# One written order for attention's steps over all pairs, more buffers and fewer fillers, in a macaron layer on eight cores

## The diff under test

Each engine's list of steps with offsets becomes one written list over all eight pairs (`QO2.3` is step QO2 of pair 3), and each engine runs its steps in just that order. The raw vectors and the sums of squares get two buffers each, the values three. The fillers ahead of the first transposes, the first scores and the fourth scores are dropped, and the others become about half. The output is stored in two pieces from within the second feed-forward part. The lists are cut here.

```diff
-def ffn(nc, x, tiles, ident, tie, weights, loaded, pre, hb, zeroed=None, opening=None, bn=None, bn_next=None):
+def ffn(nc, x, tiles, ident, tie, weights, loaded, pre, hb, zeroed=None, opening=None, bn=None, bn_next=None, closing=None):
...
+        if closing:
+            @block.sync
+            def _(sp):
+                closing(sp, x_added)
...
-            keep_clock(nc, ident, ps[7][:, 0:P], 9 if opening else 5)
+            keep_clock(nc, ident, ps[7][:, 0:P], 5 if opening else 2)
...
-            keep_clock(nc, ident, ps[7][:, 0:P], 8 if opening else 4)
+            keep_clock(nc, ident, ps[7][:, 0:P], 4 if opening else 2)
...
-            keep_clock(nc, ident, ps[0][:, 0:P], 3)
+            keep_clock(nc, ident, ps[0][:, 0:P], 1)
...
-                keep_clock(nc, ident, ps[5][:, 0:P], 12)
+                keep_clock(nc, ident, ps[5][:, 0:P], 7)
...
-PE_STEPS = """
-    PV2@-1 S00/0,2 S20/6,1 T301/4 S21/0,5 Y/2,3@-1 QX1/4@+2 T311/1 T010/6 T000/5 QO3/0@+2 QO2/2@+2 T310/4 QO1/1@+2
-    C0/5@+1 QO0/6@+2 C1/2@+1 QX0/3@+2 C2/4@+1 T300/6 T100/1 T210/0 T211/3 T110/5 T200/2 T201/6 S30/1,4@+1 S10/5,3@+1
-    S31/2,0@+1 PV0 PV1 PV3
-ACT_STEPS = """
-    Tc301 EX01 EX00 EX10 QXc1@+2 EX21 QOc3@+2 QOc2@+2 EX20 Ch0@+1 QOc1@+2 QOc0@+2 Ch1@+1 QXc0@+2 Ch2@+1 Tc300 Tc100
-    Tc110 Tc211 Tc201 Tc210 NE EX30@+1 EX31@+1 EX11@+1 O
-DVE_STEPS = """
-    SM311 TR@-1 SM110 SM100 SM000 SM010 SM210 SM200 SM211 SM201 Yd0@-1 Tc311 Tc000 Tc010 Yd1@-1 Tc310 Cl0@+1 Cl1@+1
-    ND@+1 Cl2@+1 Tc200 RS@+2 SM300@+1 RM@+2 SM310@+1 SM301@+1
-POOL_STEPS = """
-    NP NA@+1 SQ2@+3 SQ0@+3 SQ1@+3 TS@+1 NW@+3 NM2@+3 NM0@+3 NM1@+3 NU@+3
...
+BANKS = """
+    C0/5 C1/2 C2/4 QO0/6 QO1/1 QO2/2 QO3/0 QX0/3 QX1/4 S00/0,2 S10/5,3 S20/6,1 S21/0,5 S30/1,4 S31/2,0 T000/5 T010/6
+    T100/1 T110/5 T200/2 T201/6 T210/0 T211/3 T300/6 T301/4 T310/4 T311/1 Y/2,3
...
+PE_ORDER = """
+    QO0.0 QO2.0 QO1.0 QO3.0 QX0.0 QX1.0 QO0.1 QX0.1 QO2.1 QO3.1 QO1.1 QX1.1 NV.0 QO2.2 QX1.2 C0.0 QX0.2 C1.0 C2.0
+    QO1.2 QO0.2 QO3.2 S10.0 S30.0 S31.0 QX0.3 S20.0 S00.0 QO0.3 T310.0 S21.0 T300.0 QO2.3 T311.0 T301.0 QO3.3 T000.0
+    C1.1 QO1.3 QX1.3 C0.1 PV3.0 T201.0 C2.1 T100.0 T210.0 T110.0 T200.0 T211.0 T010.0 S30.1 S10.1 S31.1 PV2.0 PV1.0
+    S20.1 S00.1 PV0.0 T301.1 QO0.4 S21.1 Y.0 QX1.4 T000.1 QO1.4 QO2.4 QO3.4 T010.1 C0.2 T310.1 C1.2 T311.1 QX0.4
...
+    T311.6 T310.6 S21.6 Y.5 T301.6 T300.6 T100.6 T000.6 T210.6 C2.7 C1.7 C0.7 T010.6 PV3.6 T211.6 T110.6 T200.6 T201.6
+    S30.7 S10.7 S31.7 S20.7 PV1.6 PV0.6 PV2.6 S00.7 T310.7 T300.7 T311.7 Y.6 S21.7 T301.7 T100.7 T010.7 T000.7 PV3.7
+    T110.7 T201.7 T210.7 T211.7 T200.7 PV0.7 PV1.7 PV2.7 Y.7
...
+ACT_ORDER = """
+    QOc0.0 QOc2.0 QOc1.0 QOc3.0 QXc0.0 QXc1.0 QOc0.1 QOc2.1 QOc1.1 QOc3.1 QXc1.1 QXc0.1 NV.0 QOc2.2 QXc1.2 Ch0.0 Ch1.0
+    Ch2.0 QXc0.2 QOc1.2 QOc0.2 QOc3.2 EX11.0 EX31.0 EX30.0 QOc0.3 EX00.0 EX10.0 QXc0.3 QOc2.3 Tc300.0 Tc301.0 EX20.0
+    QOc3.3 Ch1.1 QOc1.3 QXc1.3 EX01.0 Ch0.1 EX21.0 Tc201.0 Ch2.1 NE.0 Tc100.0 Tc110.0 Tc211.0 Tc210.0 EX30.1 EX10.1
...
+DVE_ORDER = """
+    RS.0 RM.0 RS.1 Cl0.0 RM.1 Cl1.0 Cl2.0 ND.0 SM110.0 SM310.0 SM300.0 SM311.0 SM301.0 SM200.0 SM100.0 SM000.0 SM010.0
+    SM210.0 Tc310.0 SM201.0 SM211.0 Tc311.0 Tc000.0 ND.1 RS.2 RM.2 Cl0.1 Cl1.1 Cl2.1 Tc200.0 Tc010.0 SM300.1 SM310.1
...
+POOL_ORDER = """
+    SQ0.1 SQ1.1 SQ2.1 NM2.0 NU.0 NW.1 NM1.1 NM0.1 SQ0.2 NM2.1 NU.1 SQ2.2 SQ1.2 NA.0 SQ1.3 NW.2 NU.2 TS.0 NM1.2 SQ2.3
...
+def read_order(text):
+    return [(read_step(word[:-2]), int(word[-1])) for word in text.split()]
...
-        v = [sb(f"v{r}", [P, NK, P]) for r in range(2)]
+        v = [sb(f"v{b}", [P, NK, P]) for b in range(3)]
...
-        vectors = sb("vectors", [P, 3, 4, 2, DH])
-        tile_vectors = vectors[:, :, :, :, :].rearrange("p g t v d -> p (g t) (v d)")
+        vectors = [sb(f"vectors{b}", [P, 3, 4, 2, DH]) for b in range(2)]
+        tile_vectors = [a[:, :, :, :, :].rearrange("p g t v d -> p (g t) (v d)") for a in vectors]
         square = sb("square", [P, 3, 4, 2, DH])
         tile_squares = square[:, :, :, :, :].rearrange("p g t v d -> p (g t) (v d)")
-        norm2 = sb("norm2", [P, 3, 4, 2])
+        norm2 = [sb(f"norm2{r}", [P, 3, 4, 2]) for r in range(2)]
...
-        scaled = sb("scaled", [P, SLOTS, P])
+        scaled = tile_vectors[0][:, 0:SLOTS, :]
...
-        pe_steps, banks = read_steps(PE_STEPS)
-        act_steps, dve_steps, pool_steps = (read_steps(s)[0] for s in (ACT_STEPS, DVE_STEPS, POOL_STEPS))
+        banks = read_banks(BANKS)
+        pe_order, act_order, dve_order, pool_order = (read_order(s) for s in (PE_ORDER, ACT_ORDER, DVE_ORDER, POOL_ORDER))
...
-                    if pair == 0 and len(seen_scores) in (0, 3):
-                        keep_clock(nc, ident, outT[:, 0:P], 12 if not seen_scores else 8)
-                    if pair == 0:
-                        seen_scores.append(s)
...
-                            ins = nc.tensor.matmul(outT[own[h], P * t:P * t + P], v[r][:, j, own[h]], probT[t][:, h, P * j:P * j + P], start=(j == 0), stop=(j == keys - 1))
+                            ins = nc.tensor.matmul(outT[own[h], P * t:P * t + P], v[pair % 3][:, j, own[h]], probT[t][:, h, P * j:P * j + P], start=(j == 0), stop=(j == keys - 1))
...
-                    if (s, pair) == (first_fill[-1], 0):
-                        null_part()
+                if s[0] == "NV":
+                    null_part()
                 if s[0] == "C":
                     g = s[1]
-                    if pair == 0 and g == 0:
-                        pe.wait_ge(nvo_ready, 1)
-                        keep_clock(nc, ident, outT[:, 0:P], 12)
...
-            keep_clock(nc, ident, ring[spare][:, 0:P], 10)
+            keep_clock(nc, ident, ring[spare][:, 0:P], 6)
...
-            keep_clock(nc, ident, outT[:, 0:P], 14)
+            keep_clock(nc, ident, outT[:, 0:P], 7)
...
-                        ins = nc.scalar.copy(v[1 - r][:, 2 * t, :], bank[:, 0:P])
+                        ins = nc.scalar.copy(v[(pair - 1) % 3][:, 2 * t, :], bank[:, 0:P])
                     if pair < HP:
-                        if pair:
-                            act.wait_ge(normed[0], pair)
-                            act.wait_ge(normed[1 + t // 2], pair)
-                        ins = nc.scalar.copy(tile_vectors[:, t:SLOTS + 2 * t + 1:SLOTS + t, :], bank[:, P:3 * P].rearrange("p (c d) -> p c d", c=2))
+                        if pair > 1:
+                            act.wait_ge(normed[0], pair - 1)
...
-                        dve.wait_ge(inverse_norms, 1)
-                        nc.vector.tensor_reduce(norm2[:, :, :, :].rearrange("p g t v -> p (g t v)"), square[:, :, :, :, :].rearrange("p g t v d -> p (g t v) d"), AX.X, ALU.add).then_inc(reduced, 1)
+                        nc.vector.tensor_reduce(norm2[r][:, :, :, :].rearrange("p g t v -> p (g t v)"), square[:, :, :, :, :].rearrange("p g t v d -> p (g t v) d"), AX.X, ALU.add).then_inc(reduced, 1)
...
-        ffn(nc, x, OWN, ident, tie, weights, None, "f2_", hb2, bn=bn_2)
-        with nc.Block("end") as block:
-            @block.sync
-            def _(sp):
-                sp.dma_start(out.rearrange("(t p) d -> p t d", p=P), x[:, 0:OWN, :]).then_inc(stored, 16)
-                sp.wait_ge(stored, 16)
+        def store(sp, x_added):
+            for m in range(OWN // 2):
+                sp.wait_ge(x_added, m + 1)
+                sp.dma_start(out.rearrange("(t p) d -> p t d", p=P)[:, 2 * m:2 * m + 2, :], x[:, 2 * m:2 * m + 2, :]).then_inc(stored, 16)
+            sp.wait_ge(stored, OWN // 2 * 16)
+        ffn(nc, x, OWN, ident, tie, weights, None, "f2_", hb2, bn=bn_2, closing=store)
```

More of the change, by code:

```diff
@@ new lines @@
+"""
+ACT_ORDER = """
+    QOc0.0 QOc2.0 QOc1.0 QOc3.0 QXc0.0 QXc1.0 QOc0.1 QOc2.1 QOc1.1 QOc3.1 QXc1.1 QXc0.1 NV.0 QOc2.2 QXc1.2 Ch0.0 Ch1.0
+    Ch2.0 QXc0.2 QOc1.2 QOc0.2 QOc3.2 EX11.0 EX31.0 EX30.0 QOc0.3 EX00.0 EX10.0 QXc0.3 QOc2.3 Tc300.0 Tc301.0 EX20.0
+    QOc3.3 Ch1.1 QOc1.3 QXc1.3 EX01.0 Ch0.1 EX21.0 Tc201.0 Ch2.1 NE.0 Tc100.0 Tc110.0 Tc211.0 Tc210.0 EX30.1 EX10.1
+    EX31.1 O.0 Tc301.1 EX01.1 EX00.1 QOc0.4 EX11.1 QXc1.4 EX20.1 QOc2.4 QOc3.4 QOc1.4 EX21.1 Ch0.2 Ch1.2 QXc0.4 NE.1
+    Ch2.2 Tc300.1 Tc100.1 Tc110.1 Tc211.1 Tc201.1 Tc210.1 EX10.2 EX30.2 EX31.2 O.1 Tc301.2 QOc1.5 QOc2.5 QOc0.5 QXc1.5
+    EX00.2 EX01.2 EX21.2 EX20.2 Tc300.2 QOc3.5 Ch1.3 Tc201.2 Ch0.3 QXc0.5 EX11.2 Tc210.2 Ch2.3 Tc100.2 Tc211.2 Tc110.2
+    NE.2 EX30.3 EX31.3 O.2 EX11.3 Tc301.3 EX01.3 EX00.3 EX10.3 QXc1.6 EX21.3 QOc3.6 QOc2.6 EX20.3 Ch0.4 QOc1.6 QOc0.6
+    Ch1.4 QXc0.6 Ch2.4 Tc300.3 Tc100.3 Tc110.3 Tc211.3 Tc201.3 Tc210.3 NE.3 EX30.4 EX31.4 EX11.4 O.3 EX00.4 EX01.4
+    EX10.4 Tc301.4 EX21.4 EX20.4 QOc2.7 QOc0.7 Ch0.5 QOc1.7 Tc211.4 Ch1.5 QXc1.7 Tc100.4 Tc300.4 QOc3.7 NE.4 Ch2.5
+    Tc110.4 Tc210.4 QXc0.7 Tc201.4 EX31.5 EX30.5 EX01.5 O.4 QOc2.8 QXc0.8 Tc301.5 EX11.5 EX00.5 QOc1.8 EX21.5 EX10.5
+    QOc0.8 EX20.5 Ch0.6 QOc3.8 Ch1.6 QXc1.8 Tc300.5 Ch2.6 Tc211.5 NE.5 Tc100.5 Tc210.5 Tc110.5 Tc201.5 EX30.6 EX31.6
```

(89 more changed lines are left out.)

24 lines of the change are left out of this document (10 added, 14 removed).

## What the kernel has to compute

```python
x = x + 0.5 * _L0_ffn_ref(_layernorm(x), ...)      # x: (4, 1024, 128)
x = x + _L0_attn_ref(_layernorm(x), ...)           # 16 heads of 64, causal
x = x + 0.5 * _L0_ffn_ref(_layernorm(x), ...)

def _L0_attn_ref(x, gamma, w_q, w_kv, null_kv, q_scale, k_scale, w_out):
    ...
    k = concat([null_k (2 per head), k]); v = concat([null_v, v])
    q = _l2norm(q) * q_scale
    k = _l2norm(k) * k_scale
    sim = einsum('bhid,bhjd->bhij', q, k) * 8.0 + dist * slopes
    attn = softmax(where(causal_mask, -max, sim))
    return einsum('bhij,bhjd->bhid', attn, v) (heads side by side) @ w_out
```

## Baseline

| | before |
|---|---|
| time, median of 3 runs | 266.89 us (266.6 to 268.86) |
| the profiled execution: time | 265.18 us |
| its span on the slowest core (core 0) | 263.3 us |
| spans of the eight cores | 257.6 to 263.3 us |
| mean granted TensorE clock, die 0 and die 1 | 0.989 and 0.997 |
| TensorE busy | 247.1 us (94%) |
| VectorE busy | 186.3 us (71%) |
| ScalarE busy | 159.2 us (60%) |
| GpSimd busy | 98.6 us (37%) |
| TensorE fillers (`keep_clock`) inside attention | 132 matmuls |
| TensorE fillers in the feed-forward parts | 194 matmuls |

### One profiled run, no edit

How to read it: one execution, slowest core, us unless ns; L and a number is a source line. 1 busy time by engine, 2 the same in 40 slices (tenths; PEclk the granted TensorE clock), 3 DMA queues, 4 the chain that set the end, 5 groups by cost and what they waited for, 6 DMA issues and landing times. The chain is left out here.

```text
span 263.3 us, 7796 instructions; the slowest of 8 cores (257.6 to 263.3 us)
## 1 busy us (share of the span) xinstructions
PE 247.1 (94%) x2983; PEld 222.9 (85%) x2983; DVE 186.3 (71%) x523; ACT 159.2 (60%) x423; POOL 98.6 (37%) x261
## 2 busy tenths in 40 slices
PE   6888969899999999999999999999999997987994
PEld 6668868899987988988988989889889886775993
DVE  3566536647689598799799799799789776355443
ACT  2425753264538948948948959859769676213321
POOL 8601709100436737437447447356364000000000
PEclk9999979979999999999999999999999999999999
DMA  6998430000000000000000000000000000000001
GB/s 140 280 309 300 123 123 0 4 0 2 0 2 1 0 2 4 1 2 1 2 2 0 2 1 4 4 0 2 0 2 1 2 2 0 2 1 4 2 2 42
DMA packets 3205, 9.08 MB, mean 34 GB/s; under 512 B 480, under 2 KB 2400, under 8 KB 2784
## 3 DMA queue, kind: packets, MB, share of 16 engines
q1 hardware_dynamic: 3168, 8.58, 10.8%
HBM read 8.31 MB, written 0.26 MB: 33 GB/s over the span
## 5 line engine op out<-in xcount | busy, mean ns | idle before, releaser
L961 ACT ACTIVATE a_prob<-a_prob,a_neg_max 128x1024 f32<-128x1024 f32 (+3 forms) x64 | 52.7, 825 | 27.2 <-DVE a_neg_max L1090 27.2
L1090 DVE CUSTOM_DVE_ANT_0 a_prob<-a_ring,dist,a_null_min 128x512 f32<-128x512 f32 (+1 forms) x64 | 44.5, 736 | 6.3 <-PE a_ring L814 6.3
L822 PE MATMUL a_ring<-ident,a_prob 128*128 128x128 f32 x320 | 40.7, 275 | 1.6 <-DVE a_probT L1076 1.6
L822 PEld LDWEIGHTS a_ring<-ident,a_prob 128*128 128x128 f32 x320 | 35.5, 141 | 5.3 <-issue 2.9
L840 PEld LDWEIGHTS a_outT<-a_probT,a_v 128*64 128x64 f32 x640 | 34.7, 137 | 2.8 <-issue 2.6
L840 PE MATMUL a_outT<-a_probT,a_v 128*64 128x128 f32 x640 | 36.9, 274 | 0.0
L954 ACT COPY a_probT<-a_ring 128x512 f32<-128x512 f32 (+1 forms) x56 | 26.3, 554 | 6.9 <-PE a_ring L822 6.9
L82 PE MATMUL f_ps<-ident 128*128 128x128 f32 x194 | 26.9, 291 | 3.6 <-POOL ident L1306 2.2
L700 POOL TENSOR_TENSOR a_unit<-a_vectors,a_rnorm 128x512 f32<-128x512 f32 x22 | 22.4, 1043 | 18.5 <-DVEq L1144 17.3
L82 PEld LDWEIGHTS f_ps<-ident 128*128 128x128 f32 x194 | 24.5, 202 | 5.5 <-POOL ident L1306 2.2
L724 POOL TENSOR_TENSOR a_square<-a_vectors 128x512 f32<-128x512 f32 x21 | 21.9, 1041 | 16.4 <-ACT a_vectors L982 14.7
(11 more groups left out here) (183 smaller groups left out, 486.9 us busy)
## 6 DMA issues: line engine op xcount, KB each, us to landing
w<-in_W SPq DMA_DIRECT2D x2, 2048.0 KB, 13.5
w_all<-in_w_qkv SPq DMA_DIRECT2D x1, 1728.0 KB, 20.8
x<-in_x SPq DMA_DIRECT2D x2, 256.0 KB, 3.9
wo<-in_w_out SPq DMA_DIRECT2D x1, 512.0 KB, 4.5
wqT<-in_w_qT SPq DMA_DIRECT2D x1, 512.0 KB, 6.8
dist<-in_dist SPq DMA_DIRECT2D x1, 512.0 KB, 8.3
out_x<-x SPq DMA_DIRECT2D x1, 256.0 KB, 2.3
small<-in_small SPq DMA_DIRECT2D x1, 69.5 KB, 3.8
```

The source lines that it names most:

```text
L822: ins = nc.tensor.transpose(bank[:, P * (j % 4):P * (j % 4) + P], prob[t][:, h, P * j:P * j + P], ident[:, :])
L961: nc.scalar.activation(p, p, ACT.Exp, bias=neg_max[a][:, t, h:h + 1], scale=-1.0, accum_out=row_sum[a][:, t, h:h + 1]).then_inc(exp_done[t ...
L1090: nc.vector.tensor_tensor_reduce(out=prob[t][:, h, first:end], in0=bank[:, 0:end - first], in1=dist[:, N - wide(t) + first:N - wide(t) + e ...
```

## Expected

TensorE was taken to set the pace in attention, with gains only at the ends. 5 + 0.8 + 0.7 + 0.3 - 0.4 = 6.4 us off 266.9 gave 260.5 us, range 256.5 to 265.5.

## Timing with the edit

New time over old: 0.963, so faster.

The changed kernel takes 257.31 us (median of four runs, 256.81 to 257.96) against 266.95 us on the same chip: 9.6 us less, a ratio of 0.963 with a 95% interval of 0.958 to 0.968. Against these the changed kernel is 7.1 and 9.4 us faster: the direction is far outside the noise, the size of the gain is known to 2 or 3 us.

The account below looks back on a forecast made before the run.

Parts of the forecast that it names:

- main term: At attention's start, 5 of the 7.7 us spent on three fillers come back as projections done ahead on TensorE's path.
- TensorE sets the pace, and the order in the middle gives almost nothing back: Attention's middle: TensorE busy for all 15.00 us of a stretch, 18.5 us a pair; reordering there wins almost nothing.
- 5 of the 7.7 us of the three fillers come back as work done ahead: Attention's start: projections of pairs 2 and 3 replace three fillers, allowed by the extra buffers; 5 us gained.
- The sum of squares moved ahead of the keys lets VectorE take up the scores up to 1.7 us earlier: Attention's start: VectorE sums the next pair's squares (1.75 us) before the keys, so scores start up to 1.7 us earlier.
- Half of the remaining fillers are worth 0.8 us at attention's end and 0.7 in the feed-forward parts, the store 0.3: Outside attention's stream: halved fillers gain 0.8 us at attention's end, 0.7 in both feed-forward parts; two-piece output store 0.3.
- 0.4 us for waits where the written order doesn't match: Written order of steps: a loss of 0.4 us set against the gains, for waits where that order doesn't match.
- One fixed order may stall TensorE 1 us a pair, and fewer fillers let the clock fall: Attention stalls about 1 us a pair, feed-forward clock loss 2 us: 270 us; chance of over 1% slower 0.08.

## Looking back

### Why the prediction was right in its direction, near in its main term and too small elsewhere

Forecast were 260.5 us and a range of 256.5 to 265.5; measured were 257.3.

**The main cause.** The changed kernel is faster because its written order puts projections of later pairs where TensorE otherwise waits for VectorE at attention's start, and because it runs fewer fillers outside those places. From the first projection to attention's last product it needs 164.3 to 166.0 us, against 169.1 before. With the old order, whether with the new buffers or not, that stretch was 169.3 to 172.2 us and the whole kernel took 264.4 or 263.7 us. With the new order and the three fillers of attention's start put back the stretch was 169.5 us on every core: order and dropped fillers pay only together. With the new order and all fillers outside attention's stream back at their old numbers the kernel took 262.5 us. No part alone gives the 257.3.

**"TensorE sets the pace, and the order in the middle gives almost nothing back."** Right. From the output product of pair 0 to that of pair 5 both kernels take 95.2 us. That is 19.04 us a pair; the forecast's 18.5 us includes the shorter end. The gain shows behind pair 5, where 26.7 us are left instead of 31.0. In the middle TensorE is busy throughout; work done ahead shortens the end.

**"5 of the 7.7 us of the three fillers come back as work done ahead."** Right in size, 4.7 us on the cores that kept their clock, and only in part for the reason given. Work done ahead accounts for about 2.9 us: 24 projection products no longer stand between the output products of pairs 5 and 7. Another 1.6 us is a wait for VectorE ahead of transposes near the end, which the kernel before has and the changed one, with its fillers or without, has not. The forecast didn't count it, so that the sum came out near is partly luck. Two runs show that it is the work in the places and not the missing fillers. The fillers dropped from the kernel before brought nothing (267.3 against 264.4 us), since they had stood in waits; put back into the changed kernel they made the stretch 5.2 us longer and the time 4.5 us (261.9), since they push real work away. The prediction gave the buffers a share in this. Alone they have none: with buffers and without the order TensorE waited 7.3 us in the stretch, as it did without both, and with the order 2.3. Whether the order needs them wasn't tried.

**"The sum of squares moved ahead of the keys lets VectorE take up the scores up to 1.7 us earlier."** This did not happen. The sum did move into a gap, but VectorE took up its first scores 17.3 us behind the first projection before and after. In the kernel before the sum held nothing up: it ended at 77.35 us, and TensorE's first score products, which start behind a filler, ended at 77.28. And with a second buffer the order also has GpSimd square the second pair while VectorE works its chain to the first pair's inverse norms, and three small steps there grew from 0.18 to about 0.9 us, 2.2 us in all. So the first transposes came 12.5 us behind the first projection, not 10.9. Holding those squares back cured the steps and gained nothing (258.8 us), because VectorE then waited 2.0 us for the squares.

**"Half of the remaining fillers are worth 0.8 us at attention's end and 0.7 in the feed-forward parts, the store 0.3."** This step failed in size: 1.8 us in the sum. The first term was right, 0.7 us at the handover behind attention. The second feed-forward part gave 0.3 us more, and the part behind the last product, where the output is stored, fell by 0.7 instead of 0.3. The part ahead of attention, where 0.7 was counted for both feed-forward parts together, fell by 2.1 us on average and 2.8 on the latest core, by the traces of eight kernels. With all these fillers back the changed kernel took 262.5 us, 5.2 more; in the old order halving them, with the store in two pieces, took the time from 267.3 to 263.7 us, 3.7 less. The prediction took the small fillers for work in waits, and ahead of attention's start most were not: from the first product that gives results back to the tokens until attention's beginning every core with the old numbers needs 6.6 us and every core with the new ones 5.5. A pause of TensorE in the first feed-forward part hides some of the gain: it is 1.3 us on average with the old numbers and 2.3 with the new, and without it the difference ahead of attention is 3.1 us. It ends 1.2 to 1.6 us behind the landing of a packet of instructions on 53 of the 55 cores that have it, so it is most likely a wait for instructions. Why it is longer with fewer fillers, and where the 2 us beyond the 1.1 at the handover to attention were spent, stays open.

**"0.4 us for waits where the written order doesn't match."** TensorE's waits in the stretch rose from 1.9 to 2.3 us, so this term was right as a balance: 1.9 us of waits are gone and 2.3 us of others, at the start, came.

**"One fixed order may stall TensorE 1 us a pair, and fewer fillers let the clock fall."** The first did not happen. The second did, in small: on two of the eight profiled cores the clock fell around the wait ahead of the first transposes, and those cores needed 1.6 us more in the stretch; a third had it at the first projections and needed 0.7 more. With the old order and no fillers it was worse, granted clocks of 0.72 to 0.84 for 15 us on one core.

### What to carry to other kernels

Where the pacing engine runs fillers, ask of each one whether it stands in a wait: drop it and look at the wait that appears. Here fillers in waits cost nothing until there was real work for their place (5.2 of 7.7 us then), and the buffers alone brought no work there; the order of the steps did. A filler that runs past the wait it covers is paid for: 1.1 us for five such products fewer at the handover to attention. Look at the far end too: work done ahead at the start was won at the end, and a wait there went with it.

### What the runs showed of the hardware

Small VectorE steps slow down beside a large GpSimd step. Three steps on 128x24 elements, each reading two inputs from SBUF, took 0.88, 0.93 and 0.85 us while GpSimd squared 128x512 blocks of 1.04 us each (3.11 us for three), and 0.18 us when GpSimd was held back. The same was seen on all eight cores. The Trainium skill, page "SBUF — State Buffer", section "SBUF: two separate sides", says that VectorE and GpSimd share a pair of ports as an exclusive lock: a VectorE operation with two SBUF inputs and a GpSimd operation that reads SBUF block each other for the whole instruction. By that rule each small step waits for the rest of the block that is running, and the trace agrees: the blocks end at 64.78, 65.85 and 66.85 us and the small steps at 64.82, 65.89 and 66.89. It works the other way too: with the squares held back, two of the three blocks met VectorE's normalisation and took 1.51 and 1.48 us instead of 1.04.

TensorE's clock can follow waits that look harmless. With the three fillers gone and the old order kept, waits of 2.0, 1.9 and 1.6 us within 14 us took the granted clock to 0.72 to 0.84 in windows of 5 us, a mix of its two levels of 1.2 and 2.4 GHz, and score products of 512 columns that started 0.23 us apart started 0.43 us apart. With the order, the one wait of 1.6 us left the clock at 1.00 behind it on six cores of eight.

Instructions can come late. In the first feed-forward part TensorE paused for 0.8 to 3.8 us on 55 of the 64 cores in the eight traces. On 53 of them it went on 1.2 to 1.6 us behind the landing of a 16384-byte packet on the instruction queue; on the nine cores without a pause that packet was there by 31.4 us. That one is the cause of the other is an inference from these times.
